# A graph layer over sorted edges: tiles of consecutive edges, batches of seven, an unrolled main part

**Profile.** How to read it: one execution, slowest core, us unless ns; L and a number is a source line. 1 busy time by engine, 2 the same in 40 slices (tenths; PEclk the granted TensorE clock), 3 DMA queues, 4 the chain that set the end, 5 groups by cost and what they waited for, 6 DMA issues and landing times.

```text
span 4247.3 us, 78401 instructions
## 1 busy us (share of the span) xinstructions
PE 2450.9 (58%) x20220; PEld 2239.2 (53%) x20220; DVE 2582.1 (61%) x12167; ACT 2254.1 (53%) x5785; POOL 3129.2 (74%) x3231
## 2 busy tenths in 40 slices
PE   3566565555556555555556556555556655565664
PEld 3455555555555555555555555555555555555554
DVE  1566666666666666666666666666666666666665
ACT  1555555555555555555555555555555555555554
POOL 0777777777777777777777777777777777777775
PEclk9777777887787777877787787778877777777777
DMA  6333333333333333333333333333333333333332
GB/s 179 109 108 107 109 108 108 108 107 108 109 108 108 108 108 108 108 108 108 108 108 108 108 108 108 109 108 108 108 108 108 108 109 108 109 108 108 107 108 83
DMA packets 277964, 463.28 MB, mean 109 GB/s; under 512 B 106688, under 2 KB 174544, under 8 KB 277664
## 3 DMA queue, kind: packets, MB, share of 16 engines
q0 software_dynamic: 154944, 422.61, 34.9%
q1 hardware_dynamic: 110200, 31.73, 3.2%
q10 hardware_dynamic: 12520, 6.40, 0.5%
HBM read 446.49 MB, written 20.40 MB: 110 GB/s over the span
## 4 chain that ended last, share of the span: by engine, by line
POOL 72%; issue 23%; ACTq 1%; POOLq 1%; PE 1%; DVE 1%; DMA 0%; ACT 0%; SPq 0%; DVEq 0%
POOL gath L454 72%; ACTq L397 1%; POOLq L89 1%; PE ps_z L379 1%; POOLq L452 0%; PE ps_rel L387 0%; DMA gath<-table,src_i 0%; DMA b_rows<-in_L_gnn_b 0%; PE ps_sum L495 0%; POOLq L269 0%; DVE diff L675 0%; DVE diff L667 0%; DVE hot_en L682 0%; SPq L423 0%; ACT scaled_x L567 0%
## 5 line engine op out<-in xcount | busy, mean ns | idle before, releaser
L454 POOL DMA_INDIRECT gath<-table,src_i x3224 | 3128.4, 970 | 1090.9 <-issue 981.7
L495 PE MATMUL ps_sum<-scaled_x,hot_en 128*128 128x131 f32 x6448 | 1240.6, 351 | 1127.6 <-DVE hot_en L682 1127.6
L495 PEld LDWEIGHTS ps_sum<-scaled_x,hot_en 128*128 128x128 f32 x6448 | 1091.7, 253 | 1215.4 <-issue 1180.0
L667 DVE TENSOR_TENSOR diff<-ps_z,gath 128x512 f32<-128x512 f32 x806 | 557.3, 692 | 1397.1 <-DMA gath<-table,src_i 1110.2
L567 ACT ACTIVATE scaled_x<-gath,wgt 128x129 f32<-128x129 f32 x3224 | 1023.2, 389 | 0.1
L480 PE MATMUL ps_z<-part,hot_ne 128*128 128x128 bf16 x9672 | 898.7, 260 | 14.4 <-ACT hot_ne L553 9.6
L559 ACT ACTIVATE wgt<-logit,b_col 128x4 f32<-128x4 f32 x806 | 238.0, 295 | 1248.1 <-DVE diff L675 1247.6
L546 ACT ACTIVATE away<-ps_rel,neg_row_no 128x512 bf16<-128x512 f32 x806 | 553.1, 686 | 526.5 <-PE ps_rel L468 514.0
L480 PEld LDWEIGHTS ps_z<-part,hot_ne 128*128 128x128 bf16 x9672 | 786.3, 121 | 29.4 <-issue 22.0
L675 DVE SCALAR_TENSOR_TENSOR diff<-diff,w_rows 128x128 f32<-128x128 f32 x3224 | 752.1, 288 | 23.5
L553 ACT ACTIVATE hot_ne<-away,ones_col 128x512 bf16<-128x512 bf16 x806 | 569.4, 706 | 0.1
(11 more groups left out here) (70 smaller groups left out, 988.2 us busy)
## 6 DMA issues: line engine op xcount, KB each, us to landing
gath<-table,src_i POOLq DMA_INDIRECT x3224
window<-in_x SPq DMA_DIRECT2D x116, 64.0 KB, 1.9
out<-yout SPq DMA_DIRECT2D x116, 64.0 KB
table<-in_x ACTq DMA_DIRECT2D x4, 1562.5 KB
all_rows<-in_x SPq DMA_DIRECT2D x12, 512.0 KB, 11.8
table<-all_rows SPq DMA_DIRECT2D x24, 256.0 KB
first_i<-in_dst SPq DMA_DIRECT2D x116, 0.5 KB, 2.7
src_i<-in_src SPq DMA_DIRECT2D x115, 14.0 KB
```

The source lines that it names most:

```text
L454: nc.gpsimd.indirect_dma_start(gath[0:parts, t, 0:2 * F], None, table, bass.IndirectOffsetOnAxis(ap=src_i[0:parts, k.parity, t:t + 1], axi ...
L495: last = nc.tensor.matmul(ps_sum[:, 0:SW], hot_en[:, b, t, :], scaled_x[:, b, t, :], start=False, stop=(stop and t == B - 1))
L667: nc.vector.tensor_tensor(diff[:, b, :, :], ps_z[b][:, :, :], gath[:, j * B:(j + 1) * B, 0:F], ALU.subtract).then_inc(z_read, 1)
```

**Timings so far.**

| | before |
|---|---|
| median time of three runs | 4249.02 us (4248.01 to 4249.25) |
| the profiled execution: its own time, its span | 4249.34 us, 4247.3 us |
| POOL busy | 3129.2 us, 74% of the span |
| DVE, PE, ACT busy | 2582.1, 2450.9, 2254.1 us (61%, 58%, 53%) |
| gathers (L454): count, mean of one | 3224, 970 ns |
| chain that ended last | POOL 72%, issue 23% |
| DMA: moved, share of the gathers' queue | 463.28 MB, 34.9% of 16 engines' span |
| granted TensorE clock, mean | 0.773 |

**Computes.**

```python
theta = x[dst] - x[src]                                            # (412500, 128)
w = sigmoid(relu(theta @ W1 + b1) @ W2 + b2)                       # (412500, 1)
agg = segment_sum(w * theta, dst, num_segments=12500)
indeg = segment_sum(ones((412500, 1)), dst, num_segments=12500)
out = layernorm(x + agg + indeg * (x @ W4 + b4), axis=-1, eps=1e-5)
```

**Change tried.** Every tile now holds 128 consecutive edges, a batch is 7 tiles, a chunk 4 batches (28 tiles as before), and the ring of gathered rows holds 6 batches (42 tiles). The program of the main part is unrolled. All edge ids are loaded once in the front part and turned by transposes on TensorE, and the checks of the windows run once over all edges. The front part also writes the three bf16 parts of each node's projected row to DRAM. Since 896 consecutive edges have their destinations within 42 nodes, one matrix of 3 x 42 = 126 rows per batch holds all three parts, and one matmul per tile replaces three; the one-hot matrix over these 126 rows is made from `dst` values that a DMA spreads over 126 partitions (`dst_rows`), instead of matmuls. The scaling of the gathered rows moves from ScalarE to VectorE.

```diff
-B = 4
-NB = 7
-K = B * NB
+BT = 7
+NB = 4
+RB = 6
+K = BT * NB
+BATCH = BT * P
+NEAR = 42
+WK = 3 * NEAR
+GT = 4
+RING = 13
...
+        def load_ids(sp, raw, ids, done):
+            cut = z.blocks * P * P
+            sp.dma_start(raw[:, 0:z.blocks, :], ids[0:cut].rearrange("(b t p) -> t b p", t=P, p=P)).then_inc(done, 16)
...
+        def table_store(sp, g):
+            slot, _ = ring(g)
+            sp.wait_ge(q_copied, g + 1)
+            sp.dma_start(in_table(table, g), rows[0:z.tp, slot * GT:(slot + 1) * GT, :]).then_inc(table_out[slot], 16)
+
+        def parts_store(sp, g):
+            s, _ = stages(g)
+            sp.wait_ge(low_ready, g + 1)
+            sp.dma_start(parts_of.rearrange("(p i m) f -> p i m f", i=z.each, m=3)[:, g * GT:(g + 1) * GT, :, :],
+                         stage[0:z.tp, s, :, :, :]).then_inc(parts_out[s], 16)
...
+        def load_dst_rows(sp, c):
+            n, lo = edges_of(c), c * CHUNK
+            sp.dma_start(dst_rows[0:WK, c % 2, 0:n],
+                         dst[lo:lo + n].rearrange("(a e) -> a e", a=1).to_broadcast([WK, n]))\
+                .then_inc(rows_of_dst_in[c % 2], 16)
...
         def windows_gpsimd(pool):
-            pool.wait_ge(const_done, 1)
-            pool.wait_ge(table_out, 16 * table_stores())
-            def body(k, batches):
-                parts = z.tail_parts if is_last(k) else P
-                pool.wait_ge(src_in[k.parity], 16 * k.nth)
-                pool.sem_inc(pool_gate, 1)
-                for j in range(batches):
-                    if not is_first(k):
-                        wait(pool, scaled, k.c * NB + j + 1)
-                        pool.sem_inc(pool_gate, 1)
-                    for t in range(j * B, (j + 1) * B):
-                        nc.gpsimd.indirect_dma_start(
-                            gath[0:parts, t, 0:2 * F], None, table,
-                            bass.IndirectOffsetOnAxis(ap=src_i[0:parts, k.parity, t:t + 1], axis=0))\
-                            .then_inc(gathered[j], 16)
-
-            all_chunks(body, pool)
+            pool.wait_ge(src_placed, len(turns))
+            wait_for_table(pool)
+            pool.sem_inc(pool_gate, 1)
+            for g in range(all_batches):
+                if g >= RB:
+                    pool.wait_ge(scaled, g - RB + 1)
+                    pool.sem_inc(pool_gate, 1)
+                for t in range(tiles_of(g)):
+                    nc.gpsimd.indirect_dma_start(
+                        gath[:, (g % RB) * BT + t, :], None, table,
+                        bass.IndirectOffsetOnAxis(ap=src_at[:, g * BT + t:g * BT + t + 1], axis=0))\
+                        .then_inc(gathered[g % RB], 16)
...
+            def own_side(g):
+                b, buf = g % 2, g % (2 * NB)
+                wait(pe, z_read, g - 1)
+                pe.wait_ge(parts_in[buf], 16 * (g // (2 * NB) + 1))
+                pe.wait_ge(hot_ready, g + 1)
+                for t in range(tiles_of(g)):
+                    last = nc.tensor.matmul(ps_z[b][:, t, :], hot_ne[0:WK, b, t * P:(t + 1) * P],
+                                            parts[0:WK, buf, :], start=True, stop=True)
...
+            def scale_rows(g):
+                b, n, lo = g % 2, tiles_of(g), (g % RB) * BT
+                dve.wait_ge(wgt_ready, g + 1)
+                v.tensor_tensor(scaled_x[:, b, 0:n, 0:F], gath[:, lo:lo + n, F:2 * F],
+                                scaled_x[:, b, 0:n, F:F + 1].to_broadcast([P, n, F]), ALU.mult).then_inc(scaled, 1)
...
+            for g in range(all_batches):
+                c, j = divmod(g, NB)
+                difference(g)
+                weigh(g)
+                if j == 0 and c:
+                    take_sums(c - 1)
+                add_logit(g)
+                one_hot_rows(g)
+                scale_rows(g)
```

More of the change, by code:

```diff
@@ L31 @@
 EPS = 1e-5
+ROUND = 12582912.0
+BT = 7
+NB = 4
+RB = 6
+K = BT * NB
+CHUNK = K * P
+BATCH = BT * P
+NEAR = 42
+WK = 3 * NEAR
+SW = F + 2
+GT = 4
+RING = 13
+STAGES = 4
+GU = 4
+ZR = 10
 class Sizes:
@@ L40, in __init__ @@
         self.chunks = edges // CHUNK
+        self.batches = self.chunks * NB
         left = edges - self.chunks * CHUNK
-        self.tail_parts = left // B
+        assert 0 < left <= BATCH
+        self.left = left
+        self.full_tiles = edges // P
+        self.last_rows = edges - self.full_tiles * P
+        assert 0 < self.last_rows < P
+        self.tiles = self.full_tiles + 1
+        self.tail_tiles = self.tiles - self.chunks * K
+        self.blocks = self.full_tiles // P
+        self.block_left = self.full_tiles - self.blocks * P
         self.last_base = nodes - P
-        assert left == self.tail_parts * B and 0 < self.tail_parts <= P
-        assert self.chunks % 2 == 1 and self.chunks >= 5
+        self.last_near = nodes - NEAR
         self.gp = max(n for n in range(1, P) if edges % (n * GU) == 0 and nodes % (n * GU) == 0)
@@ L86, in wait @@
 def wait(eng, sem, value):
-    if not (isinstance(value, int) and value <= 0):
+    if value > 0:
         eng.wait_ge(sem, value)
@@ L138, in build @@
[L138 to L149, removed]
+        raw_src = sb("raw_src", [P, z.blocks + 1, P], I32)
@@ new lines, in build @@
+        raw_dst = sb("raw_dst", [P, z.blocks + 1, P], I32)
+        src_at = sb("src_at", [P, z.tiles], I32)
+        dst_at = sb("dst_at", [P, z.tiles])
+        rel = sb("rel", [P, z.tiles], BF16)
+        first_i = sb("first_i", [P, z.batches + NB], I32)
+        near_i = sb("near_i", [P, z.batches + NB], I32)
+        near_row = sb("near_row", [P, z.batches + NB], I32)
+        near_f = sb("near_f", [P, z.batches + NB])
+        neg_ids = sb("neg_ids", [P, z.batches + NB])
+        base_i = sb("base_i", [P, z.chunks + 1], I32)
@@ new lines, in build @@
+        xT = sb("xT", [P, 2, GT * P])
+        parts = sb("parts", [P, 2 * NB, F], BF16)
+        away = sb("away", [P, 2, BATCH], BF16)
+        hot_ne = sb("hot_ne", [P, 2, BATCH], BF16)
+        hot_en = sb("hot_en", [P, 2, BT, P])
+        diff = sb("diff", [P, 2, BT, F])
+        logit = sb("logit", [P, 2, BT])
+        scaled_x = sb("scaled_x", [P, 2, BT, SW])
+        stage = raw_src[:, :, :].bitcast(BF16).rearrange("p a b -> p (a b)")[:, 0:STAGES * GT * 3 * F]\
+            .rearrange("p (s t m f) -> p s t m f", s=STAGES, t=GT, m=3)
@@ L276, in nxt @@
[L276 to L301, removed]
@@ L374, in table_tensor, with chunk_of, tiles_of, edges_of @@
-        def table_tensor(pe):
+        last_chunk = z.chunks
+        all_batches = z.batches + 1
+        id_blocks = z.blocks + 1
+        turns = [(b, min(4, id_blocks - b)) for b in range(0, id_blocks, 4)]
+        def chunk_of(g):
+            return g // NB
+        def tiles_of(g):
+            return z.tail_tiles if g == z.batches else BT
+        def edges_of(c):
+            return z.left if c == last_chunk else CHUNK
+        def block_rows(b):
+            return P if b < z.blocks else z.block_left + 1
@@ new lines, in ring, with stages, wait_for_table, wait_for_parts @@
+        def ring(n):
+            return n % RING, n // RING + 1
+        def stages(n):
+            return n % STAGES, n // STAGES + 1
+        def wait_for_table(eng):
+            for slot in range(RING):
+                eng.wait_ge(table_out[slot], 16 * len(range(slot, z.groups, RING)))
+        def wait_for_parts(eng):
+            for s in range(STAGES):
+                eng.wait_ge(parts_out[s], 16 * len(range(s, z.groups, STAGES)))
+        def load_ids(sp, raw, ids, done):
+            cut = z.blocks * P * P
+            sp.dma_start(raw[:, 0:z.blocks, :], ids[0:cut].rearrange("(b t p) -> t b p", t=P, p=P)).then_inc(done, 16)
+            sp.wait_ge(ids_clear, 1)
+            sp.dma_start(raw[0:z.block_left, z.blocks, :],
+                         ids[cut:z.full_tiles * P].rearrange("(t p) -> t p", p=P)).then_inc(done, 16)
+            sp.dma_start(raw[z.block_left:z.block_left + 1, z.blocks, 0:z.last_rows],
+                         ids[z.full_tiles * P:z.edges].rearrange("(a p) -> a p", a=1)).then_inc(done, 16)
@@ new lines, in load_firsts @@
+        def load_firsts(sp):
+            cut = z.batches * BATCH
+            sp.dma_start(firsts[0:z.batches].rearrange("(b a) -> b a", a=1),
+                         dst[0:cut].rearrange("(b e) -> b e", e=BATCH)[:, 0:1],
+                         allow_slow_non_contiguous=True).then_inc(firsts_out, 16)
+            sp.dma_start(firsts[z.batches:z.batches + 1], dst[cut:cut + 1]).then_inc(firsts_out, 16)
+            sp.wait_ge(firsts_out, 32)
+            sp.dma_start(first_i[:, 0:all_batches],
+                         firsts[0:all_batches].rearrange("(a b) -> a b", a=1).to_broadcast([P, all_batches]))\
+                .then_inc(first_in, 16)
@@ new lines, in turn_ids, with turned_columns @@
+        def turn_ids(pe, n, raw, cast, turned, placed, banks):
+            b, count = turns[n]
+            pe.wait_ge(cast, 2)
+            wait(pe, placed, n - 1)
```

(204 more changed lines are left out.)

679 lines of the change are left out of this document (300 added, 379 removed).

**Forecast.** The prediction took GpSimd's issue of gathers to bound the main part. It summed front 140, main part 4109 and tail 25 us to 4274 us, shaded to 4265 us, with 4200 to 4330 us in 8 cases of 10.

**Effect.** New time over old: 1.140, so slower.

The change made the kernel slower: 4843.5 us (median of 9 runs, 4826.5 to 4866.3) against 4249.5 us before, a ratio of 1.140 with a 95% interval of 1.138 to 1.142.

A forecast was written before the change was run, and what follows sets the result against it.

The forecast's parts named there:

- GpSimd's issue of 3223 gathers: Main part: GpSimd issuing gathers sets the time; 981.7 us of its idle time is issue, gathers 3223 instead of 3224.
- the gap of 0.30 us before each: Main part: 0.30 us idle before almost every gather, the same where a batch begins with a wait.
- the tail after the last gather: End of the kernel: 26.6 us from the last gather's end before, to stay about 25 us.
- the larger ring: Main part: more places for gathered rows lie off the path; only 0.6 us was waiting for a free place.
- the fewer matmuls: Main part: doing fewer matmuls lies off the path and gains no time.
- the main part: Stretch of the gathers, from 109.96 to 4220.74 us before; at the same 1.275 us per gather it takes 4109 us.
- the merged VectorE operations: Main part: merging VectorE operations lies off the path, so it adds nothing to the sum.
- The disturbances of some gathers: Main part: some gathers take 1.33 us instead of 0.94; a slight shrinking shades the forecast to 4265 us.
- wide VectorE operations: Main part: named as something that could also lengthen the gathers, with no size given.
- the front part: Work before the first gather: grows to 140 us, 30 more than before; 178 at the old rate, about 113 with DMA always busy.
- The 32 MB: Front part: 3.3 MB of ids, 6.4 of x, 12.8 of table and 9.6 of parts, moved nearly all before the first gather.
- The way to the other side: Main part: disturbances vanish, most gathers take 1.253 us, front stays at 140 us: 4203 us; faster had 0.33.

**Why the prediction was wrong.**

The prediction was 4265 us (4200 to 4330); the kernel took 4843.5 us. It rightly put the limit at GpSimd's issue of 3223 gathers, left the gap of 0.30 us before each as it was (982 us in all, before and after), and put the tail after the last gather at 25 us (21.6 measured). It also rightly gave the larger ring and the fewer matmuls nothing. Two terms of its sum failed.

The first and larger is the main part: the old rate of 1.275 us per gather was carried over, 4109 us, because the merged VectorE operations were taken to lie off the path. Measured were 4547 us from the first gather's start to the last one's end, and 436.7 us more of it in the gathers than before. **The main cause: a gather that begins while VectorE runs an operation with two inputs in SBUF is held until that operation has ended, and the change made these operations long.** A held gather ends 0.82 us after the operation. Three operations matter: weigh (the difference of both halves times W2), hot_en (the second one-hot matrix) and the scaling of the gathered rows. Before, weigh ran as operations of 0.29 us, hot_en as one of 0.69 us per four tiles, and the scaling ran on ScalarE; the change put all three on VectorE as single operations of about 1.1 us for seven tiles, so that 572 gathers last over 1.6 us where before none did. By the operation that they met, the held gathers lost 203 us to the scaling, 157 us to hot_en and 147 us to weigh; before, it was 34 us to weigh, 33 us to hot_en and 7 us to the split of the window. With the scaling back on ScalarE and hot_en and weigh in short operations, the mean gather fell from 1106 to 962 ns and the kernel from 4843.5 to 4392.3 us.

The prediction took the disturbances of some gathers (1.33 us instead of 0.94) as a rate to be carried over or shaded down, and named wide VectorE operations in half a sentence without a price. The trace of before could have given it:

```profile
2012.79 0.68 DVE L682 TENSOR_TENSOR hot_en<-col_no,rel 128x512 f32<-128x512 f32 x1
2012.96 1.33 POOL L454 DMA_INDIRECT gath<-table,src_i  x1 [0.30 <-issue]
```

This gather ended at 2014.29, 0.82 us after hot_en, which ended at 2013.47. A gather caught by a single operation waits at most as long as that operation still runs, so one operation of 0.69 us per four tiles cost little, and three of 1.1 us per seven tiles cost 0.14 us per gather more.

The Trainium skill (SBUF — State Buffer, section "SBUF: two separate sides") says that a VectorE operation with two SBUF inputs and a GpSimd operation that reads SBUF exclude each other for the whole instruction, and that whichever starts first has the port. By that rule, the traces agree on the gather's side: the subtraction with one input in PSUM, just as long (1.09 us), cost the 354 gathers that met it 0.4 us in all. On VectorE's side they differ: a gather takes 0.95 us, but the 202 hot_en operations beside which an unheld gather began, within 0.02 us after their start, took 1.14 us instead of 1.08, and the 266 weigh operations that began 0.1 to 0.6 us into a gather took their usual 1.09 us. VectorE did not wait for a whole gather.

The second is the front part, put at 140 us: a choice between 178 us at the old rate and about 113 us with the DMA engines always busy (the two windows of before give 111). The 32 MB were counted rightly; the trace after moved 32 MB before the first gather. But both bounds took for granted that the transfers would keep the DMA engines as busy as before or busier. The first gather came at 284 us, with a DMA share of 0.32 to 0.33 from 100 us on, against 0.58 to 0.67 before. With each transfer over 125 partitions issued as one over 112 and one over 13, the share rose to 0.83 and 0.90, the first gather began at 140.3 us, and the kernel took 4700.9 us. That this is the predicted 140 us is luck: nothing in the working singled it out between 113 and 178. 5 of 16 engines are a share of 0.31. The Trainium skill (DMA: Bandwidth & Descriptors, section "Why a DMA increments its semaphore by 16 and not by 1") says that a transfer is spread over the largest number of engines up to 16 that divides the slowest dimension of both its sides, which for 125 rows is 5; the measured share agrees.

The way to the other side that the prediction named (the disturbances gone, 4203 us) was not far from what the design can do: with the three operations and the front's transfers both changed as above the kernel took 4248.2 us, 1.0016 of before. The two gains alone, 451.2 and 142.6 us, add up to the 595.3 us of both together within 2 us, so no third cause of any size is left.

**What to carry to other kernels.**

Where GpSimd's issue of gathers sets the time, compare the end of each gather with the ends of VectorE's operations, and keep wide operations with two SBUF inputs off VectorE. What helped here was ScalarE for the scaling and short operations for weigh and hot_en; a wide subtraction with one input in PSUM held nothing. Cutting up alone is no sure remedy: with all three operations cut up but left on VectorE the kernel took 4931.5 us. Merging small operations into wide ones saves VectorE's time (weigh took 503 us as wide operations and 697 us as short ones, here off the path) and can cost it on GpSimd (here 0.14 us on each of 3223 gathers). Look at the outermost size of every transfer: a flat DMA share well under 1 while no engine is busy for half of the time, as 0.32 here with 125 rows, can mean that few DMA engines serve it; cutting it in 112 and 13 rows brought 0.83 to 0.90. A gather's rare long case is not noise until its end has been compared with what ran beside it.

**What the runs showed of the hardware that was not expected.**

Cut into seven operations of one tile, back to back, the scaling held a gather to the end of its whole run (2.32 us beside a run of 1.50 us, 454 gathers in all), while hot_en, tensor_tensor operations too, and weigh, scalar_tensor_tensor with two SBUF inputs, let a gather in after the one short operation that it met (weigh cost 485 gathers only 22 us in all). Why the scaling differs was not tried. A tensor_scalar with one tensor input and a value per partition holds a gather as well: with hot_en made that way 336 gathers end 0.82 us after the short operation that they met, which cost the one shown some 0.06 us (1.01 instead of 0.95); a wide one was not tried. And 203 MB less of DMA traffic, without any change on VectorE or GpSimd, took 101 us off the kernel, by fewer held gathers (458 over 1.6 us instead of 572) and not by shorter quiet ones (0.95 us in both).
